# Small loads moved from ScalarE's queue to SyncE's behind x, tanh later, and the steps of five engines in another order

**Trace summary.** How to read it: one execution, slowest core, us unless ns; L and a number is a source line. 1 busy time by engine, 2 the same in 40 slices (tenths; PEclk the granted TensorE clock), 3 DMA queues, 4 the chain that set the end, 5 groups by cost and what they waited for, 6 DMA issues and landing times.

```text
span 241.8 us, 5009 instructions; the slowest of 8 cores (236.2 to 241.8 us)
## 1 busy us (share of the span) xinstructions
PE 195.0 (81%) x2000; PEld 138.3 (57%) x2000; DVE 156.1 (65%) x345; ACT 118.6 (49%) x217; POOL 96.6 (40%) x108
## 2 busy tenths in 40 slices
PE   0293599899899889799899695988289892999994
PEld 0130343543766677577576574757168661989684
DVE  0016576866877835776979979798974628766331
ACT  0105069449225493639678658567729100187200
POOL 2000200666404078943559477462905400057400
PEclk9999599689999999999999798899859998599999
DMA  3699991040140003970001313000000000000011
GB/s 68 196 297 344 327 277 44 0 145 33 13 161 0 3 0 49 342 309 3 0 4 34 144 34 142 3 0 3 0 3 3 0 3 1 0 3 3 4 38 38
DMA packets 8951, 18.55 MB, mean 77 GB/s; under 512 B 2976, under 2 KB 3200, under 8 KB 8416
## 3 DMA queue, kind: packets, MB, share of 16 engines
q1 hardware_dynamic: 8432, 18.19, 23.8%
q10 hardware_dynamic: 496, 0.04, 0.1%
HBM read 17.77 MB, written 0.46 MB: 75 GB/s over the span
## 4 chain that ended last, share of the span: by engine, by line
PE 45%; DVE 20%; ACT 14%; POOL 6%; issue 6%; DMA 6%; SPq 3%; ACTq 0%; DVEq 0%; POOLq 0%
PE ps L1230 6%; DMA xt<-in_x 6%; PE ps L1106 5%; PE ps L1058 5%; PE ps L1195 4%; PE ps L997 4%; DVE half_max L822 4%; ACT tern L654 4%; PE ps L1156 3%; PE ps L1049 3%; PE ps L1123 3%; SPq L511 3%; DVE fb L908 2%; PE ps L1127 2%; PE ps L1125 2%
## 5 line engine op out<-in xcount | busy, mean ns | idle before, releaser
L373 POOL TENSOR_TENSOR e_room<-e_room 125x448 f16<-125x448 f32 x39 | 43.7, 1141 | 40.0 <-ACT e_room L682 39.8
L997 PE MATMUL ps<-e_room,proj_t 128*125 128x512 f32 x72 | 38.5, 686 | 11.3 <-DMA e_room<-in_wv 11.3
L458 POOL TENSOR_SCALAR rows<-rows,fc_inv 128x512 f32<-128x512 f32 (+1 forms) x20 | 20.8, 1052 | 32.9 <-DVE fc_inv L853 32.9
L822 DVE TENSOR_REDUCE half_max<-ps 112x2 f32<-112x750 f32 x32 | 29.8, 931 | 5.6 <-PE ps L1073 5.6
L997 PEld LDWEIGHTS ps<-e_room,proj_t 128*125 128x125 f32 x72 | 15.1, 220 | 29.0 <-issue 29.0
L673 ACT ACTIVATE e_room<-ps,score_scale 125x896 f32<-125x896 f32 x24 | 24.1, 1005 | 13.0 <-PE ps L1106 12.5
L1058 PE MATMUL ps<-ctx_s,wk_s 128*128 128x375 f16 x144 | 25.3, 323 | 0.0
L1106 PE MATMUL ps<-queries,keys 64*125 64x224 f16 x288 | 22.4, 273 | 1.9 <-ACT e_room L673 1.1
L1123 PE MATMUL ps<-vals,e_room 125*128 125x65 f16 x192 | 21.1, 198 | 2.9 <-POOL e_room L373 2.3
L682 ACT ACTIVATE e_room<-e_room 125x896 f16<-125x896 f32 x24 | 22.4, 948 | 0.3
L1123 PEld LDWEIGHTS ps<-vals,e_room 125*128 125x128 f16 x192 | 18.2, 101 | 6.0 <-POOL e_room L373 2.8
(11 more groups left out here) (169 smaller groups left out, 385.3 us busy)
## 6 DMA issues: line engine op xcount, KB each, us to landing
rows<-in_w_fc SPq DMA_DIRECT2D x4, 1024.0 KB, 12.2
rows<-in_w_proj SPq DMA_DIRECT2D x4, 1024.0 KB, 6.9
stage_q<-in_wq SPq DMA_DIRECT2D x4, 512.0 KB, 15.9
stage_q<-in_wo SPq DMA_DIRECT2D x1, 2048.0 KB, 11.4
e_room<-in_wv SPq DMA_DIRECT2D x3, 512.0 KB, 13.4
fc_t<-in_wk SPq DMA_DIRECT2D x3, 512.0 KB, 13.4
proj_t<-in_ctx_t SPq DMA_DIRECT2D x3, 375.0 KB, 11.1
xt<-in_x SPq DMA_DIRECT2D x1, 448.0 KB, 13.7
```

The lines of the kernel that those rows point to most:

```text
L373: return eng.tensor_tensor(e_halves(pair, 1, b)[:, hh, :], e32[:, b, hh, :], e_halves(pair, 0, b)[:, hh, :], ALU.subtract)
L822: last = v.tensor_reduce(found, ps[0:SUB, M_BANK:M_BANK + 2, 0:KH], AX.X, ALU.max)
L997: return mm(bank[0:KT, :], ctx32_c[:, d, c * KT:(c + 1) * KT], wv32_c[:, d, half * D:(half + 1) * D], start=(d == 0), stop=(d == CCH - 1))
```

**Timings so far.**

- time, median of 3 runs: 242.23 us (241.01 to 247.48)
- the profiled execution: 243.55 us, span of its slowest core 241.8 us (cores 236.2 to 241.8)
- mean granted TensorE clock of that core: 0.929
- TensorE busy: 195.0 us, 81%
- VectorE busy: 156.1 us, 65%
- ScalarE busy: 118.6 us, 49%
- GpSimd busy: 96.6 us, 40%

**Reference program.**

```python
def layernorm(x, eps=1e-5):
    return (x - mean(x)) / sqrt(var(x) + eps)

# x (8, 224, 512), ctx (8, 750, 384); H = 16 heads of 64
def xattn(x, ctx):                       # one batch element per core
    q, k, v = x @ Wq, ctx @ Wk, ctx @ Wv          # inner width 1024
    attn = softmax(q @ k.T * 64 ** -0.5)          # per head, 224 x 750
    return (attn @ v) @ Wo + bo

def bitlinear(x, w):                     # ternary weight, scale of each row
    scale = clip(mean(abs(w), axis=1), 1e-5, None)
    return x @ (clip(round(w / scale), -1, 1) * scale).T

def ffn(x):
    h = bitlinear(x, w_fc) + gate * (x @ v.T @ fast_b.T @ u.T)   # 512 -> 2048
    return bitlinear(relu(h) ** 2, w_proj)                       # 2048 -> 512

x = x + tanh(g_xattn) * xattn(layernorm(x), ctx)
out = x + tanh(g_ffn) * ffn(layernorm(x))
```

**Change tried.** The five small loads (three scalars, v_low, fast_b_t) are issued by SyncE after x and ahead of wk, where ScalarE had issued them at the start. ScalarE's tanh becomes a step that stands behind S.0.2. The steps of all engines stand in another order; no step is added but tanh.0, and none is removed. The diff, with the lists cut to the lines that begin and end them:

```diff
@@ ORDER
     "sync": """
-        tern.0 tern.1 load.0 tern.2 tern.3 tern.4 tern.5
+        tern.0 tern.1 tern.2 load.0 tern.3 tern.4 tern.5
     "scalar": """
-        peak.wv.2 peak.wv.1 peak.wv.0 X.0 V.0 cut.ctx.0 cut.ctx.1 V.1 V.2 V.3 peak.wk.1 peak.wq.2 sum.0 peak.wq.0
-        V.4 V.5 X.1 cut.ctx.2 cut.wk.0 cut.wk.1 V.6 X.2 X.3 V.7 cut.wk.2 V.8 sum.1 V.9 V.10 Q.0 K.0.0 K.0.1 Q.1
+        peak.wv.0 peak.wv.2 peak.wv.1 X.0 peak.wq.0 peak.wk.1 cut.ctx.0 V.0 V.1 V.2 V.3 peak.wq.2 sum.0 V.4
+        cut.ctx.1 X.1 V.5 cut.wk.0 cut.ctx.2 V.6 cut.wk.1 V.7 X.2 cut.wk.2 V.8 sum.1 X.3 V.9 K.0.0 Q.0 K.0.1 K.1.0
+        Q.1 K.1.1 sum.2 Q.2 V.10 R.0 Q.3 V.11 S.0.0 sum.3 E.0.0 S.0.1 E.0.1 Q.4 Q.5 S.0.2 tanh.0 E.0.2 Q.6 K.2.0 R.1
...
     "vector": """
-        peak.ctx.2 peak.ctx.0 copies.fb norm.0 peak.ctx.1 amax.ctx amax.wv peak.wk.2 scale.ctx_wv peak.wq.3 V.0 V.1
-        peak.wk.0 cut.ctx.0 peak.wq.1 amax.wk V.2 amax.wq rowscale.0 cut.ctx.1 V.3 cut.ctx.2 V.4 scale.wk_wq V.5
+        peak.ctx.1 peak.ctx.2 peak.ctx.0 amax.ctx amax.wv norm.0 peak.wk.0 scale.ctx_wv peak.wk.2 V.0 V.1 peak.wq.1
+        peak.wq.3 amax.wk V.2 amax.wq cut.ctx.0 rowscale.0 scale.wk_wq V.3 round.0 V.4 V.5 copies.fb V.6 cut.ctx.1
...
-        M.6.1.0 K.7.0 round.6 O.4 K.7.1 M.6.1.1 L.5.2.0 M.7.0.0 A.10 T.12 T.13 rowscale.7 A.11 M.7.0.1 pscale.0
-        M.7.1.0 M.7.1.1 cut.wo.1 round.7 L.6.1.1 A.12 O.5 L.7.1.0 A.13 PB.0 cut.wo.2 A.14 cut.wo.3 T.14 A.15 O.6
-        T.15 O.7
+        K.7.0 O.4 M.6.1.1 cut.fb.0 K.7.1 M.7.0.0 L.5.2.0 T.12 M.7.0.1 rowscale.7 A.10 pscale.0 A.11 M.7.1.0 T.13
+        M.7.1.1 cut.wo.1 PB.0 L.6.1.1 A.12 round.7 cut.wo.2 L.7.1.0 cut.wo.3 A.13 O.5 O.6 A.14 A.15 T.14 O.7 T.15
     "tensor": """
-        VF.0 V.0 X.0 V.1 X.1 CE.ctx_wv V.2 V.3 V.4 X.2 V.5 V.6 FB.0 CE.wk_wq V.7 V.8 X.3 T.0 T.1 V.9 V.10 Q.0 K.0.0
-        K.0.1 Q.1 T.2 M.0.0.0 K.1.0 M.0.0.1 K.1.1 M.0.1.0 T.3 Q.2 M.0.1.1 Q.3 V.11 R.0 M.1.0.0 T.4 M.1.0.1 S.0.0 T.5
+        VF.0 V.0 V.1 V.2 V.3 X.0 CE.ctx_wv X.1 V.4 V.5 CE.wk_wq V.6 V.7 X.2 V.8 T.0 T.1 X.3 FB.0 V.9 K.0.0 Q.0 K.0.1
+        K.1.0 M.0.0.0 T.2 Q.1 M.0.0.1 T.3 K.1.1 M.0.1.0 Q.2 M.0.1.1 V.10 Q.3 R.0 M.1.0.0 V.11 S.0.0 M.1.0.1 T.4 T.5
...
-        A.11 S.6.1 M.7.1.0 S.6.2 M.7.1.1 O.5 PB.0 R.7 P.0.0 S.7.0 A.12 S.7.1 A.13 S.7.2 P.0.1 P.0.2 T.14 P.0.3 O.6
-        A.14 P.0.4 A.15 P.0.5 P.1.0 P.1.1 P.1.2 P.0.6 P.1.3 T.15 O.7 P.1.4 P.1.5 P.0.7 P.1.6 P.1.7
+        A.11 S.6.1 M.7.1.0 S.6.2 PB.0 M.7.1.1 O.5 P.1.0 R.7 P.0.0 S.7.0 A.12 S.7.1 A.13 S.7.2 P.0.1 P.0.2 P.0.3
+        P.0.4 P.1.1 O.6 A.14 P.1.2 A.15 P.0.5 T.14 O.7 T.15 P.0.6 P.0.7 P.1.3 P.1.4 P.1.5 P.1.6 P.1.7
@@ SyncE
-            for name, src in (("x", x_v), ("wk", wk), ("wq", wq), ("rows", 0), ("rows", 1), ("u", u), ("bo", bo)):
-                if name == "x":
+            for name, src in (("x", x_v), ("small", 0), ("wk", wk), ("wq", wq), ("rows", 0), ("rows", 1), ("u", u), ("bo", bo)):
+                if name == "small":
+                    for n, gg in enumerate((g_xattn, g_ffn, gate)):
+                        sp.dma_start(scal[:, n:n + 1], gg.to_broadcast([P, 1])).then_inc(s_small, 16)
+                    sp.dma_start(v32, v_low).then_inc(s_lowrank, 16)
+                    sp.dma_start(fbt[:], fast_b_t).then_inc(s_lowrank, 16)
+                elif name == "x":
                     sp.dma_start(xt[:], src).then_inc(s_x, 16)
@@ ScalarE
-            for n, gg in enumerate((g_xattn, g_ffn, gate)):
-                act.dma_start(scal[:, n:n + 1], gg.to_broadcast([P, 1])).then_inc(s_small, 16)
-            act.dma_start(v32, v_low).then_inc(s_lowrank, 16)
-            act.dma_start(fbt[:], fast_b_t).then_inc(s_lowrank, 16)
-            act.wait_ge(s_small, 48)
-            a.activation(tanh_g[:], scal[:, 0:2], ACT.Tanh).then_inc(s_tanh, 1)
-
             for step in order["scalar"]:
...
-                if kind == "X":
+                if kind == "tanh":
+                    act.wait_ge(s_small, 48)
+                    a.activation(tanh_g[:], scal[:, 0:2], ACT.Tanh).then_inc(s_tanh, 1)
+                elif kind == "X":
```

More of the change, by code:

```diff
@@ L150 @@
     "sync": """
-        tern.0 tern.1 load.0 tern.2 tern.3 tern.4 tern.5
+        tern.0 tern.1 tern.2 load.0 tern.3 tern.4 tern.5
     """,
     "gpsimd": """
-        norm.0 tern.0 cut.wk.0 cut.wk.2 tern.1 tern.2 L.0.0.0 L.0.0.1 L.0.1.0 L.0.1.1 tern.3 umake.0 L.0.2.1 L.1.0.0
+        norm.0 tern.0 cut.wk.0 cut.wk.2 tern.1 tern.2 L.0.0.0 L.0.0.1 L.0.1.0 tern.3 L.0.1.1 L.0.2.1 umake.0 L.1.0.0
         L.1.0.1 L.1.1.0 L.1.2.0 L.1.2.1 L.2.0.0 L.2.0.1 L.2.1.1 L.2.2.0 L.2.2.1 L.3.0.0 tern.4 L.3.1.0 L.3.1.1
-        L.3.2.0 L.3.2.1 L.4.0.1 tern.5 residual.0 L.4.1.0 L.4.1.1 L.4.2.0 tern.6 L.5.0.0 L.5.0.1 L.5.1.0 L.5.1.1
@@ L157 @@
-        L.5.2.1 L.6.0.0 L.6.0.1 tern.7 L.6.1.0 L.6.2.0 L.6.2.1 L.7.0.0 L.7.0.1 L.7.1.1 L.7.2.0 L.7.2.1
+        L.3.2.0 L.3.2.1 tern.5 residual.0 L.4.0.1 L.4.1.0 L.4.1.1 L.4.2.0 tern.6 L.5.0.0 L.5.0.1 L.5.1.0 L.5.1.1
+        L.5.2.1 L.6.0.0 L.6.0.1 L.6.1.0 tern.7 L.6.2.0 L.6.2.1 L.7.0.0 L.7.0.1 L.7.1.1 L.7.2.0 L.7.2.1
     """,
     "scalar": """
-        peak.wv.2 peak.wv.1 peak.wv.0 X.0 V.0 cut.ctx.0 cut.ctx.1 V.1 V.2 V.3 peak.wk.1 peak.wq.2 sum.0 peak.wq.0
-        V.4 V.5 X.1 cut.ctx.2 cut.wk.0 cut.wk.1 V.6 X.2 X.3 V.7 cut.wk.2 V.8 sum.1 V.9 V.10 Q.0 K.0.0 K.0.1 Q.1
@@ L162 @@
[L162 to L166, removed]
@@ L167 @@
-        E.7.1 S.7.2 E.7.2 O.6 O.7
+        peak.wv.0 peak.wv.2 peak.wv.1 X.0 peak.wq.0 peak.wk.1 cut.ctx.0 V.0 V.1 V.2 V.3 peak.wq.2 sum.0 V.4
+        cut.ctx.1 X.1 V.5 cut.wk.0 cut.ctx.2 V.6 cut.wk.1 V.7 X.2 cut.wk.2 V.8 sum.1 X.3 V.9 K.0.0 Q.0 K.0.1 K.1.0
+        Q.1 K.1.1 sum.2 Q.2 V.10 R.0 Q.3 V.11 S.0.0 sum.3 E.0.0 S.0.1 E.0.1 Q.4 Q.5 S.0.2 tanh.0 E.0.2 Q.6 K.2.0 R.1
+        Q.7 K.2.1 S.1.0 K.3.0 S.1.1 E.1.0 E.1.1 S.1.2 E.1.2 cut.fb.0 K.3.1 O.0 R.2 peak.wo.2 peak.wo.0 S.2.0 E.2.0
+        sum.4 S.2.1 K.4.0 S.2.2 E.2.1 R.3 E.2.2 K.4.1 O.1 S.3.0 E.3.0 S.3.1 E.3.1 S.3.2 K.5.0 O.2 K.5.1 R.4 E.3.2
@@ L168 @@
+        S.4.0 sum.5 cut.wo.0 K.6.0 S.4.1 E.4.0 S.4.2 cut.wo.1 K.6.1 E.4.1 R.5 E.4.2 S.5.0 sum.6 O.3 S.5.1 K.7.0 O.4
+        E.5.0 S.5.2 E.5.1 K.7.1 E.5.2 R.6 sum.7 cut.wo.2 S.6.0 E.6.0 S.6.1 cut.wo.3 E.6.1 S.6.2 E.6.2 R.7 S.7.0
+        E.7.0 S.7.1 E.7.1 S.7.2 E.7.2 O.5 O.6 O.7
     """,
     "vector": """
-        peak.ctx.2 peak.ctx.0 copies.fb norm.0 peak.ctx.1 amax.ctx amax.wv peak.wk.2 scale.ctx_wv peak.wq.3 V.0 V.1
-        peak.wk.0 cut.ctx.0 peak.wq.1 amax.wk V.2 amax.wq rowscale.0 cut.ctx.1 V.3 cut.ctx.2 V.4 scale.wk_wq V.5
@@ L172 @@
[L172 to L176, removed]
@@ L177 @@
-        round.4 K.5.1 bound.0 M.5.0.0 peak.wo.3 T.8 M.5.0.1 amax.wo A.6 T.9 rowscale.5 scale.wo round.5 K.6.0
-        M.5.1.0 A.7 K.6.1 L.4.0.0 M.5.1.1 cut.fb.0 T.10 M.6.0.0 M.6.0.1 rowscale.6 A.8 L.4.2.1 T.11 A.9 O.3 cut.wo.0
-        M.6.1.0 K.7.0 round.6 O.4 K.7.1 M.6.1.1 L.5.2.0 M.7.0.0 A.10 T.12 T.13 rowscale.7 A.11 M.7.0.1 pscale.0
-        M.7.1.0 M.7.1.1 cut.wo.1 round.7 L.6.1.1 A.12 O.5 L.7.1.0 A.13 PB.0 cut.wo.2 A.14 cut.wo.3 T.14 A.15 O.6
-        T.15 O.7
+        peak.ctx.1 peak.ctx.2 peak.ctx.0 amax.ctx amax.wv norm.0 peak.wk.0 scale.ctx_wv peak.wk.2 V.0 V.1 peak.wq.1
@@ new lines @@
+        peak.wq.3 amax.wk V.2 amax.wq cut.ctx.0 rowscale.0 scale.wk_wq V.3 round.0 V.4 V.5 copies.fb V.6 cut.ctx.1
+        V.7 cut.wk.1 cut.ctx.2 rowscale.1 V.8 T.0 T.1 FB.0 V.9 round.1 K.0.0 Q.0 K.0.1 M.0.0.0 K.1.0 T.2 peak.fb.0
+        M.0.0.1 Q.1 M.0.1.0 T.3 amax.fb K.1.1 Q.2 M.0.1.1 rowscale.2 V.10 M.1.0.0 round.2 Q.3 M.1.0.1 V.11 T.4
+        M.1.1.0 T.5 rowscale.3 Q.4 Q.5 M.1.1.1 Q.6 K.2.0 Q.7 L.0.2.0 K.2.1 M.2.0.0 A.0 scale.fb round.3 M.2.0.1 A.1
+        K.3.0 M.2.1.0 U.0 M.2.1.1 U.1 L.1.1.1 K.3.1 O.0 peak.wo.1 M.3.0.0 T.6 M.3.0.1 peak.wo.3 M.3.1.0 A.2 M.3.1.1
@@ new lines @@
+        K.4.0 T.7 A.3 L.2.1.0 M.4.0.0 K.4.1 amax.wo M.4.0.1 A.4 ubound.0 rowscale.4 O.1 A.5 M.4.1.0 L.3.0.1 M.4.1.1
+        round.4 K.5.0 O.2 K.5.1 bound.0 scale.wo M.5.0.0 rowscale.5 T.8 A.6 M.5.0.1 T.9 M.5.1.0 round.5 M.5.1.1
+        M.6.0.0 K.6.0 K.6.1 L.4.0.0 A.7 T.10 T.11 L.4.2.1 M.6.0.1 A.8 M.6.1.0 rowscale.6 O.3 A.9 cut.wo.0 round.6
+        K.7.0 O.4 M.6.1.1 cut.fb.0 K.7.1 M.7.0.0 L.5.2.0 T.12 M.7.0.1 rowscale.7 A.10 pscale.0 A.11 M.7.1.0 T.13
+        M.7.1.1 cut.wo.1 PB.0 L.6.1.1 A.12 round.7 cut.wo.2 L.7.1.0 cut.wo.3 A.13 O.5 O.6 A.14 A.15 T.14 O.7 T.15
@@ L182 @@
     """,
     "tensor": """
-        VF.0 V.0 X.0 V.1 X.1 CE.ctx_wv V.2 V.3 V.4 X.2 V.5 V.6 FB.0 CE.wk_wq V.7 V.8 X.3 T.0 T.1 V.9 V.10 Q.0 K.0.0
-        K.0.1 Q.1 T.2 M.0.0.0 K.1.0 M.0.0.1 K.1.1 M.0.1.0 T.3 Q.2 M.0.1.1 Q.3 V.11 R.0 M.1.0.0 T.4 M.1.0.1 S.0.0 T.5
-        M.1.1.0 S.0.1 Q.4 S.0.2 M.1.1.1 Q.5 Q.6 Q.7 C.fb K.2.0 R.1 K.2.1 M.2.0.0 S.1.0 A.0 K.3.0 S.1.1 M.2.0.1 A.1
-        M.2.1.0 U.0 U.1 K.3.1 O.0 M.2.1.1 S.1.2 T.6 M.3.0.0 R.2 T.7 S.2.0 M.3.0.1 A.2 S.2.1 K.4.0 A.3 M.3.1.0 K.4.1
-        M.3.1.1 S.2.2 M.4.0.0 R.3 O.1 S.3.0 M.4.0.1 A.4 S.3.1 M.4.1.0 A.5 K.5.0 O.2 M.4.1.1 K.5.1 S.3.2 B.0 T.8 R.4
@@ L189 @@
```

(13 more changed lines are left out.)

**Predicted.** The prediction took the kernel as bound by TensorE wherever work is at hand, the rest being waits. Its sum was 242.2 - 3.4 (start) - 2.0 (end of attention) = 236.8 us, range 231 to 242.5 us.

**Effect.** Run time went down by 4.0%.

The changed kernel took 0.960 of the time of the kernel before (95% interval 0.954 to 0.966), which is 9.7 us of the 242.07 us (median of four) of the kernel before. Two of its four runs, 242.69 and 241.62 us, fell into a slower state that any kernel on eight cores can fall into, so the ratio compares undisturbed runs, here 232.19 and 231.92 us, and the median over all four, 236.91 us, says nothing of the change. The profiled execution took 232.19 us (slowest core's span 230.2 us, cores 224.1 to 230.2, granted clock of that core 0.932).

What follows compares the result with a forecast made beforehand.

Steps and rivals of the forecast that it cites:

- the start: Ahead of X.0: five V terms, 4.4 us, fill TensorE's 6.21 us wait for normalised x; less 1 us, 3.4 us gained.
- steps are only swapped: From 60 to 190 us: no gain counted; TensorE's wait for row maxima stays about 9.4 us, VectorE's work being the same.
- The forecast's premise: From 30 to 60 us TensorE was nearly always busy, so work done earlier should mostly stay gained: 3.4 us.
- The end of attention: Behind P.0.7: three more P.1 steps, 1.96 us, cut TensorE's wait for normalised rows from 3.7 to about 1.7 us: 2.0 gained.
- The queues: At the loads: without ScalarE's issues, SyncE issues the last of Wv and x some 2 us earlier; counted as nothing.
- the maxima of Wv ahead of the norm: On VectorE, before the norm: taking these maxima first makes normalised x ready about 1 us later.
- The strongest way to a slower kernel: VectorE's rearranged list doubles the waits for row maxima, 9.4 us more, giving 246.2 us; slower by over 2%: chance 0.11.

**Why the size was missed: one step beside GpSimd, not the start.**

The change made the kernel 9.7 us faster (ratio 0.960, 0.954 to 0.966) where 5.4 us were forecast. The direction was right. Of the two terms of the sum one was right in size and one wrong in its cause, and the largest term was missing: the wait behind one step of VectorE that ran beside GpSimd. That the time still lay in the forecast's range owes something to luck, for the forecast did not see the larger half of the gain.

**The main cause.** In the kernel before, VectorE multiplied a 128 x 128 identity by four scales just when GpSimd ran a chain of instructions. The four took 5.02 us, and TensorE waited 4.2 us for the row maximum queued behind them. Within and behind that wait the granted clock was at half for 6.8 to 10.2 us on every core. In the changed kernel they stand where GpSimd is idle for 0.6 us and took 0.87 us. Moving that one step by two places in the kernel before, and nothing else, gave 5.2 us (ratio 0.979, 0.970 to 0.987), half of what the whole change gave. The stretch of attention in which it lies then took 92.2 us instead of 95.6, against 92.4 after the whole change, and the granted clock from 165 to 180 us was 0.89 to 1.00 instead of 0.66 to 0.78. The forecast held that between 60 and 190 us "steps are only swapped" and that TensorE would wait about 9.4 us for row maxima again, "since VectorE's work is the same". That step failed: the wait came to 3.1 us. The work is the same, but the time that it takes depends on what GpSimd does meanwhile. The sign was there to read: the row of 5.02 us for four small multiplications stood in the chain of the kernel before. A mean of 1.3 us each, beside 0.93 us for a reduction of 112 x 750, asks for an explanation.

The Trainium skill, page "SBUF — State Buffer", section "Who interferes with whom", has the rule: copies and `tensor_scalar` on VectorE can take a port pair that GpSimd also uses, for the whole instruction, and "Issue order, not op shape, decides who blocks." The traces agree: the multiplications took 0.22 us each when free of GpSimd (0.87 us for four) and 1.0 to 2.0 us each beside it. The second, third and fourth each started just when an instruction of GpSimd ended (170.90, 172.84 and 173.84 us). It also says that on trn2 a `tensor_reduce` never contends; the row maximum took 0.93 us at 168.55 us and 0.93 again at 174.90 us beside a busy GpSimd.

**The start, forecast at 3.4 us, came to 2.6 us at the first values of attention, but not for the reason given.** The forecast held that five V terms done inside the wait for the normalised x would stay gained. With these terms put back behind X.0, TensorE waited 4.3 us longer there and the ratio was still 0.958. With the small loads put back on ScalarE, x landed 2.9 us later and the ratio was 0.959. So neither is worth anything in the changed kernel. The forecast's premise, that TensorE is nearly always busy from 30 to 60 us, held for the kernel before (28.3 of 30 us on its slowest core) and not for the changed one (25.6).

Two things lie behind that. The first rows of w_fc landed at a median of 32.6 us before the change and after it. In the changed kernel VectorE waited for their sums on every core, and the first values of attention came 57.8 to 59.1 us behind the landing, whether it was at 30.9 or at 34.4 us. Then, in VectorE's list, came the same kind of collision as in attention: eight copies of 16 x 16 took 5.22 us beside GpSimd's cutting of wk, where they had taken 0.69 us at their early place in the kernel before, and TensorE stood still for 4.2 us until the step that needs them (FB.0) could run. Moving those copies to a place where GpSimd is nearly idle took another 2.5% off (ratio 0.935) and brought the first values 6.2 us earlier, 5.3 of them behind the landing of the rows. Where the 2.6 us that did stay come from is not settled. No run isolates them, and with the V terms put back they became 4.9 us. In the run in which one step of attention alone was moved, and the start was left as before, the first values stood 1.2 us earlier too, so a part may be scatter between executions.

**The end of attention was right in mechanism and too small.** The wait for the second layernorm was forecast to fall from 3.7 to 1.7 us; it fell to 1.8. With the three P.1 steps put back it was 3.7 us again and the stretch 1.9 us longer, on every core, though the time rose by only 1.0 us with overlapping intervals, so that this term is shown in the trace and not by the time. The stretch from the last values to that point shrank by 3.4 us in all (11.5 to 8.1). The other 1.5 us, not in the forecast, belong to the P.1 steps that moved to before the last values and to P.0.6 and P.0.7 standing straight behind O.7: the same moves in the kernel before, with two others, gave the same 8.1 us. Work moved ahead of the last values is not gained by that alone: there it made the stretch of attention 1.6 us longer than with the one step of VectorE moved.

**The queues, counted as nothing,** were read rightly as to the sum. The issues did get shorter without ScalarE's (1.73 against 0.44 us on the slowest cores, by the median 1.1 against 0.47). The estimate that the maxima of Wv ahead of the norm make the normalised x about 1 us later was good: its first use, X.0, stood 6.8 us behind the landing of x instead of 5.8. But x landed 3.1 us earlier, so X.0 started 2.5 us earlier all the same (median 22.6 against 25.1); the time did not gain by it, for the reasons above.

**The strongest way to a slower kernel,** waits for row maxima twice as long, did not come about: they fell from 9.4 to 3.1 us.

**What stays open.** The parts don't add up exactly: one step moved gives 5.2 us, with the tail and the V terms 7.7 us, all 9.7 us. The last 2 us lie somewhere in the reordering of the middle or the start. That the four multiplications would cost as much if they were put beside GpSimd in the changed kernel was not tried; there only their length, 0.87 to 0.88 us on every core, speaks. How much of each gain is the wait itself and how much the half clock behind it was not separated either.

**What to carry to other kernels.**

Look in the profile of a hand-ordered kernel for rows of VectorE that are too long for their size: here 128 x 128 in a mean of 1.3 us where 0.22 is enough, and 16 x 16 in 0.65 us where 0.12 is. Each was a copy or a `tensor_scalar` between SBUF tensors run beside GpSimd. Set such a step where GpSimd waits, before any engine's list is reordered as a whole, since one such move gave 5 us and another 6 us. And don't count time won at the start as won until the next wait for another engine or a load has been checked: 4.3 us of TensorE's time and 2.9 us of the landing of x were worth nothing here, since the rows of w_fc landed when they had landed before.

**What the runs showed of the hardware.**

- Copies and multiplications of VectorE in float32 between SBUF tensors took nearly six times as long beside a busy GpSimd: 5.02 against 0.87 us for four of 128 x 128, 5.22 against 0.94 us for eight of 16 x 16. The size of the instructions did not matter: a 16 x 16 copy carries 1/64 of the elements of a 128 x 128 multiplication, and the eight copies lost 4.3 us where the four multiplications lost 4.2.
- Within and behind the waits of 4.2 us that these collisions gave TensorE, the granted clock was at half (1.2 GHz) for 6.8 to 10.2 us on all eight cores, in the kernel before at the row maximum and in the changed kernel at FB.0. With the one step moved, it was 1.00 from 165 to 180 us on six cores and 0.89 on two; with the copies moved, it was 1.00 from 44 to 58 us on all eight.
- SyncE's fifth to seventh issues of loads took a median of 0.47 us when ScalarE issued nothing (0.43 to 1.03) and 1.1 us when ScalarE had issued five small loads by then (0.54 to 2.32), for the same transfers. The first three took 0.42 us or less either way. The rows issued last of the early ones left 1.9 us later with all issues on SyncE (median 14.1 us against 12.2) and landed at the same time (32.6 against 32.4).
- Leaving TensorE idle 4.3 us longer at the start went together with first values 2.4 us earlier. The eight copies took about 2.5 instead of 5.2 us on six cores, and 0.7 us may be the earlier landing of the rows of w_fc; the rest was not divided further.
